# A graph network's attention layer and two convolutions moved to running sums over sorted edges

### What does this kernel compute?

```python
# layer 0: graph attention, 8 heads of 16
p = (x @ W_proj).reshape(N, H, F)
s = leaky_relu(sum(p * a_src, -1)[src] + sum(p * a_tgt, -1)[tgt], 0.2)
e = exp(s - max(s))
att = e / (segment_sum(e, tgt)[tgt] + EPS)
out = elu(segment_sum(p[src] * att[:, :, None], tgt) + x @ W_skip)
x = layernorm(x + out)
# layer 1: two convolutions, 64 hidden features
h = sigmoid(segment_sum((x @ w1)[src] * edge_weight, dst) + b1)
out = sigmoid(segment_sum((h @ w2)[src] * edge_weight, dst) + b2)
x = layernorm(x + out)
# layer 2: scores leaky_relu(x[seg] @ w_n + edge_emb @ w_e + b), softmax over seg, weighted sum, gelu
# layer 3: three steps of agg = segment_sum(edge_weight * (h @ W[i])[src], dst); h = gru(agg, h)
```

### Which lines change?

The attention layer and both convolutions take the form of the gated steps. A score pass goes over 98 node tiles (skip term, ELU, norm, first hidden rows, with no edge sum) and 49 slot tiles (rows of both ends gathered from `x`, projected, raw scores kept on chip). An attended pass makes running sums for the slots and issues the 196 entries and 196 look-ups that number them. A hidden pass does the first convolution for the slots and the second for the node tiles as if nothing came in; a last pass does the second for the slots and puts their rows over those of the node tiles. Two of the four zeroed tables are dropped. The scores of the second attention gather whole node rows in place of one score. In the gated steps 60 in place of 80 node tiles of the last step are mixed into the step before it; the last step's messages are gathered ahead, parked in DRAM and loaded from there; VectorE's order within a time step changes.

```diff
-    g.agg_hid = g.dram("agg_hid", [ZERO_ROWS, HID])
-    g.agg_hid2 = g.dram("agg_hid2", [ZERO_ROWS, HID])
...
+def scores_pass(g, x, dst, proj, e_sb):
+
+    nc, slots = g.nc, g.slots
+    g.x1 = g.dram("x1", [N, D])
+    g.hid = g.dram("hid", [N + EP, HID])
+    g.slot_x, g.slot_skip = g.dram("gat_slot_x", [EP, D]), g.dram("gat_slot_skip", [EP, D])
+    nodes = [Item("node", 0, t) for t in range(TILES)]
+    cells = [Item("slot", 0, t) for t in range(SLOT_TILES)]
...
+                def fetch(item):
+                    for e, idx in enumerate((dst.other_i, dst.key_i)):
+                        if item.t >= X:
+                            pool.wait_ge(*turned.this((("from", "to")[e], cells[item.t - X])))
+                            if e == 1:
+                                if x_kept.at(item) >= X:
+                                    pool.wait_ge(*x_kept.back(item, X))
+                        for j in range(NJ):
+                            pool.indirect_dma_start(
+                                out=end_of(e, item)[:, j, :], out_offset=None, in_=x,
+                                in_offset=bass.IndirectOffsetOnAxis(ap=idx[:, slots.column(item.t * NJ + j)], axis=0)).then_inc(*ends_there[e].inc(item, 16))
+
+                fetch(cells[0])
+                fetch(cells[1])
+                for time in times:
+                    item = at(time - 1)
+                    if item is not None and not item.slot:
+                        ln.power(pool, item)
+                    item = at(time)
+                    if item is not None and item.slot and item.t + 2 < SLOT_TILES:
+                        fetch(cells[item.t + 2])
...
+                def products(item):
+                    if item is None:
+                        return
+                    if not item.slot:
+                        pe.wait_ge(*copied.this(("x", item)))
+                        x_t = turned_of(("x", item))
+                        if summed.at(item) >= 1:
+                            pe.wait_ge(*summed.back(item, 1))
+                        for j in range(NJ):
+                            last = nc.tensor.matmul(skip_ps[:, j * D:(j + 1) * D], x_t[:, j * P:(j + 1) * P],
+                                                    g.w_skip[:, 0:D], start=True, stop=True)
+                        last.then_inc(*multiplied.inc(item))
+                        return
+                    if raw_there.at(item) >= 1:
+                        pe.wait_ge(*raw_there.back(item, 1))
+                    for job, out, weight in ((("from", item), from_ps, g.w_proj[:, 0:W]), (("to", item), to_ps, g.w_skip[:])):
+                        pe.wait_ge(*copied.this(job))
+                        x_t = turned_of(job)
+                        for j in range(NJ):
+                            last = nc.tensor.matmul(out[:, j // 2, (j % 2) * W:(j % 2 + 1) * W],
+                                                    x_t[:, j * P:(j + 1) * P], weight, start=True, stop=True)
+                    last.then_inc(*multiplied.inc(item))
...
+                def lows(item):
+                    v.wait_ge(*powered.this(item))
+                    v.wait_ge(*xin_there.this(item))
+                    if summed.at(item) >= 2:
+                        v.wait_ge(*summed.back(item, 2))
+                    k = lowered.at(item) % 2
+                    nc.vector.scalar_tensor_tensor(low[:, k, :], power[:, k, :], 1.0, rows_of(item),
+                                                               ALU.min, ALU.add).then_inc(*lowered.inc(item))
+
+                def sums(item):
+                    v.wait_ge(*lowered.this(item))
+                    if x1_kept.at(item) >= Y:
+                        v.wait_ge(*x1_kept.back(item, Y))
+                    if ln.done.at(item) >= Y:
+                        v.wait_ge(*turned.this(("y", nodes[ln.done.at(item) - Y])))
+                    nc.vector.scalar_tensor_tensor(y_of(item), skip_ps[:], 0.0, low[:, lowered.at(item) % 2, :],
+                                                              ALU.max, ALU.add).then_inc(*summed.inc(item))
+
+                def edges(item):
+                    v.wait_ge(*multiplied.this(item))
+                    w2 = lambda a: a[:, :, 0:2 * W].rearrange("p b (j w) -> p b j w", w=W)
+                    nc.vector.tensor_copy(
+                        proj[:, item.t].rearrange("p (b j) w -> p b j w", b=2), w2(from_ps)[:, :, :, 0:D]).then_inc(*from_there.inc(item))
+                    v.wait_ge(*skip_there.this(item))
+                    nc.vector.tensor_tensor(
+                        e_sb[:, item.t * NJ:(item.t + 1) * NJ, :].rearrange("p (b j) h -> p b j h", b=2),
+                        w2(from_ps)[:, :, :, D:W],
+                        skip[:, item.t % OUTS, :, D:W].rearrange("p (b j) h -> p b j h", b=2), ALU.add).then_inc(*raw_there.inc(item))
+
+                for time in times:
+                    old, older, item = at(time - 1), at(time - 2), at(time)
+                    if older is not None and not older.slot:
+                        ln.shifts(v, older)
+                    if old is not None and not old.slot:
+                        ln.averages(v, old)
+                    if item is not None and not item.slot:
+                        lows(item)
+                    if old is not None and not old.slot:
+                        ln.spread(v, old)
+                    if item is not None and not item.slot:
+                        sums(item)
+                        v.wait_ge(*summed.this(item))
+                        ln.moments(v, item, y_of(item))
+                    if item is not None and item.slot:
+                        edges(item)
...
+                b = 0
+                for time in times:
+                    if at(time - 3) is not None:
+                        ln.power(pool, at(time - 3))
+                    for u in range(8):
+                        if b < CH:
+                            slots.enter(pool, bound, b, named)
+                        elif b < 2 * CH:
+                            if b == CH:
+                                pool.wait_ge(named.sem, named.base + 16 * CH)
+                            slots.look_up(pool, b - CH, looked)
+                        b += 1
+                assert b >= 2 * CH
+                pool.wait_ge(looked.sem, looked.base + 16 * CH)
...
+                def weigh(item):
+                    if item is None:
+                        return
+                    rows = by_head(flat(proj[:, item.t]))
+                    exps = e_sb[:, item.t * NJ:(item.t + 1) * NJ, :].rearrange("p j h -> p (j h)")
+                    nc.vector.tensor_tensor(rows, rows, wide(exps), ALU.mult).then_inc(*weighed.inc(item))
+
+                def running(item, out, of, parts, done, there):
+                    k = item.t % SUMS
+                    v.wait_ge(*there.this(item))
+                    first = 0.0
+                    if item.t:
+                        if done.at(item) >= 1:
+                            v.wait_ge(*done.back(item, 1))
+                        first = out[:, 1 - k, NB - 1:NB]
+                    nc.vector.tensor_tensor_scan(out[:, k, :], goes_on[0:parts, item.t % MASKS, :], of, first,
+                                                          ALU.mult, ALU.add).then_inc(*done.inc(item))
+
...
+                for time in times:
+                    dens(at(time - 1))
+                    sums(at(time))
+                    rdens(at(time - 1))
+                    weigh(at(time + 1))
+                    means(at(time - 1))
+                    lows(at(time - 2))
+                    ts(at(time - 1))
+                    adds(at(time - 2))
+                    if at(time - 4) is not None:
+                        ln.shifts(v, at(time - 4))
+                    if at(time - 2) is not None:
+                        v.wait_ge(*added.this(at(time - 2)))
+                        ln.moments(v, at(time - 2), y_of(at(time - 2)))
+                        ln.averages(v, at(time - 2))
+                        ln.spread(v, at(time - 2))
...
+                for item in cells[0:G - 2]:
+                    fetch(item)
+                for time in times:
+                    if a_node(time - 2) is not None:
+                        ln.power(pool, a_node(time - 2))
+                    item = cell(time)
+                    if item is not None and item.t + G - 2 < SLOT_TILES:
+                        fetch(cells[item.t + G - 2])
+
...
+                for time in times:
+                    if a_node(time - 3) is not None:
+                        ln.shifts(v, a_node(time - 3))
+                    if a_node(time - 1) is not None:
+                        ln.averages(v, a_node(time - 1))
+                    if cell(time + 2) is not None:
+                        scale(cell(time + 2))
+                    if a_node(time) is not None:
+                        item = a_node(time)
+                        v.wait_ge(*y_there.this(item))
```

(174 more changed lines are left out.)

1394 lines of the change are left out of this document (877 added, 517 removed).

### What does the profiler show before the change?

One profiled execution on the slowest core, in us unless ns is written; L12 is line 12 of the kernel. 1 busy time (PEld: TensorE's weight loads), 2 busy tenths in 40 slices (PEclk: granted clock), 3 DMA queues, 4 the chain that ended last, 5 costly groups with the idle time before them and its releaser, 6 DMA issues. The chain is left out here.

```text
span 8585.6 us, 101871 instructions
## 1 busy us (share of the span) xinstructions
PE 4939.6 (58%) x19115; PEld 3368.4 (39%) x19115; DVE 4982.0 (58%) x18193; ACT 2967.7 (35%) x6054; POOL 4719.4 (55%) x4692
## 2 busy tenths in 40 slices
PE   6577710077774444445438537600399988887764
PEld 5556610045663333335325334400255533333332
DVE  3789910044882112236673274399777778877754
ACT  3023300012771001135301001188666655555422
POOL 0057837765556767745565574555666532222577
PEclk9988855555885555555555555555699999999877
DMA  6157752223771101157412322255566654454322
GB/s 210 51 186 232 227 117 55 57 68 89 187 187 33 22 20 23 22 142 142 102 41 70 111 50 58 83 191 190 168 202 204 195 164 156 157 158 137 108 75 62
DMA packets 875942, 1020.01 MB, mean 119 GB/s; under 512 B 271546, under 2 KB 527119, under 8 KB 874914
## 3 DMA queue, kind: packets, MB, share of 16 engines
q1 hardware_dynamic: 673746, 781.47, 31.6%
q0 software_dynamic: 145216, 158.58, 8.0%
q10 hardware_dynamic: 56720, 77.30, 2.6%
HBM read 555.10 MB, written 474.45 MB: 120 GB/s over the span
## 5 line engine op out<-in xcount | busy, mean ns | idle before, releaser
L1016 PE MATMUL pass_sum_ps<-pass_scaled,pass_same 128*128 128x136 f32 (+1 forms) x784 | 278.4, 474 | 883.2 <-DVE pass_carry L1000 709.2
L1045 ACT COPY pass_sums<-pass_sum_ps 128x129 f32<-128x129 f32 (+2 forms) x980 | 241.3, 246 | 1562.4 <-PE pass_sum_ps L1029 1528.9
L1029 PE MATMUL pass_sum_ps<-pass_sums,pass_carry 1*128 1x129 f32 (+2 forms) x1960 | 740.3, 479 | 48.4 <-ACT pass_sums L1045 48.4
L1016 PE MATMUL pass_sum_ps<-pass_rowbuf,pass_same 128*128 128x129 f32 (+1 forms) x1176 | 420.4, 475 | 430.3 <-DMA pass_rowbuf<-hid_a,pass_stage_gather 288.4
L1304 POOL TENSOR_TENSOR pass_ln_rstd<-pass_ln_ve,minus_half 128x4 f32<-128x4 f32 x294 | 331.9, 1129 | 560.2 <-DVE pass_ln_ve L1297 508.4
L2471 PE MATMUL pass_gate_ps<-pass_node_h,w_hid 128*128 128x512 f32 x1176 | 606.2, 641 | 41.5 <-ACT pass_new L2505 41.5
L2693 POOL DMA_INDIRECT pass_msgs<-h,slot_ref x392 | 408.2, 1041 | 320.4 <-PE pass_turn_ps L1262 164.0
L1029 PEld LDWEIGHTS pass_sum_ps<-pass_sums,pass_carry 1*128 1x128 f32 x1960 | 487.5, 308 | 243.0 <-issue 118.5
L2520 ACT ACTIVATE pass_new<-pass_new,b_in 128x512 f32<-128x512 f32 x441 | 317.8, 721 | 717.5 <-DVE pass_new L2590 383.0
L1016 PEld LDWEIGHTS pass_sum_ps<-pass_scaled,pass_same 128*128 128x128 f32 x784 | 193.1, 315 | 946.9 <-DVE pass_carry L1000 585.3
L951 POOL DMA_INDIRECT agg_dst<-pass_sums,pass_stage_scatter x392 | 409.6, 1045 | 268.4 <-ACT pass_sums L1045 134.6
(11 more groups left out here) (281 smaller groups left out, 14865.7 us busy)
## 6 DMA issues: line engine op xcount, KB each, us to landing
h<-pass_rows_out SPq DMA_DIRECT2D x294, 256.0 KB
pass_agg<-agg_dst SPq DMA_DIRECT2D x196, 272.0 KB
pass_xin<-in_x_dram SPq DMA_DIRECT2D x196, 256.0 KB
x<-pass_x_sb ACTq DMA_DIRECT2D x196, 256.0 KB
pass_xin<-x SPq DMA_DIRECT2D x196, 256.0 KB
pass_rows_in<-x SPq DMA_DIRECT2D x196, 256.0 KB
h_turned<-pass_node_new SPq DMA_DIRECT2D x196, 256.0 KB
pass_node_h<-h_turned SPq DMA_DIRECT2D x196, 256.0 KB
```

What stands on the lines that cost most here:

```text
L1016: nc.tensor.matmul(sum_ps[:, u, 0:wide], same[:, half, u, :], scaled[:, half, u, 0:wide], start=True, stop=False)
L1029: ins = nc.tensor.matmul(sum_ps[:, u, 0:wide], carry[0:1, half, u, :], prev, start=False, stop=True)
L1045: ins = nc.scalar.copy(sums[:, half, u, 0:wide], sum_ps[:, u, 0:wide])
```

### How long did it take before?

| what | us |
|---|---|
| median of 3 runs (8523.68 to 8529.4) | 8527.02 |
| profiled execution, its span | 8587.37, 8585.6 |
| projection of the attention layer | 10 to 270 |
| sort, sides and slots | 270 to 1255 |
| attention layer: scores, edge pass, finish pass | 1270 to 1744, to 2085, to 2640 |
| convolutions: edge pass, edge pass, finish pass | 2640 to 3140, to 3690, to 4205 |
| second attention: both ends, finish pass | 4205 to 5530, to 6130 |
| gated steps | 6130 to 8585 |

### Did it help?

The kernel now needs 12.6% less time.

| | before | after |
|---|---|---|
| median, us | 8525.35 (4 runs, 8519.68 to 8529.4) | 7454.09 (4 runs, 7450.15 to 7458.44) |
| ratio, 95% interval | 1 | 0.8744 (0.8729 to 0.8759) |
| span of the profiled execution, us | 8585.6 | 7453.4 |
| VectorE, GpSimd busy over the span | 58%, 55% | 67%, 59% |

The kernel is 1071 us shorter. The profiled execution of before took 60 us more than its median, so differences read off the two traces add up to 1132 us. In them the first operation of the sort comes at 49.4 us and no longer at 284.0 (235 us); the sort takes 850 us, to its last scatter, in place of 858; from there to the first copy of the gated steps 4331 us in place of 4996 (665); the gated steps 2223 in place of 2447 (224).

The account below looks back on a forecast made before the run. New passes were priced mainly by GpSimd's indirect issues, about 1.4 us each with gap. Savings of 775 us from layers, perhaps 15 from zeroing and some 90 from the gated tail led to 7640 us, range 7450 to 7900.

Parts of the forecast that it names:

- the layers: Projection and three layers ahead of the gated steps: 3195 us removed, new passes and constants 2420 us, a saving of 775 us.
- zeroing that is dropped: Zeroing of tables no longer done: a saving of perhaps 15 us.
- the gated steps: Tail of the gated steps: with gathers moved ahead, VectorE's 9 us per tile replace 11.6, some 90 us saved.
- The reason given for the old passes: Old passes, 1270 to 4205 us: no engine full; sums, carries and GpSimd's scatters wait for one another chunk by chunk.
- The layers' four new passes: Passes replacing the old layers, priced mainly by GpSimd's issues: score 740 us, attended 620, hidden 440, second layer 610.
- constants: Constants, counted in the new layers' sum of 2420 us: 10 us.
- the scores of the second attention: Attention scores: they stay at GpSimd's issues, 285 us for 196, with no change.
- The way to slower: Single skip bank serialises engines: score pass doubles, three other passes half as long again, 4035 us, ending at 9260; slower 0.04.

### Why the time came out as it did

The kernel became 1071 us faster, and the forecast had been 887 us faster, at 7640 us: 775 from the layers, about 15 from zeroing that is dropped, and some 90 from the gated steps. The main cause of the outcome: GpSimd issues the layers' indirect DMAs one after the other, and in the layers' new form it waits far less between them for other engines. With the gated steps of before put back whole and all else left in its new form, the kernel took 7687.6 us, so the layers are worth 838 of the 1071 us. By the traces, GpSimd's waiting for other engines fell from 827 of 3195 us to 209 of 2327; some 57 of these 618 us are not the change's, as with the same finish passes another kernel waited 325.1 us there for variances in place of 382.5. It fell because the projection (260 us, with no GpSimd work in it) and the two finish passes (of some 500 us each, with 382.5 us of waiting for variances) no longer stand as passes of their own but run beside the gathers. The issues themselves fell from 1568 to 1372, and GpSimd's work with the gaps behind issues by 250 us. Runs show what the layers are worth together, and that GpSimd's issues set the new score pass and the old convolutions' edge passes; for the other passes it is read off the trace alone.

The measured 7454 us lies at the lower end of the forecast's range, 7450 to 7900, 4 us inside it. That it lies inside is luck: 104 us of the gain come from two parts of the change that had no price in the sum.

Point by point:

- **The reason given for the old passes was wrong where it was tried.** The prediction said that in the old edge passes "sums, carries and GpSimd's scatters wait for one another chunk by chunk". The kernel before without the carry product in the two convolutions' edge passes took 8492.3 us, 34 less, though TensorE's busy time in each fell from 240 to 91 us. What held them was GpSimd: in the second, 392 gathers and scatters of about 1.0 us and 0.3 us of gap make 404 + 118 = 522 of 538 us. "No engine is full" was a misreading of a busy column that leaves those gaps out. In the attention layer's edge pass it may hold: there GpSimd, with its gaps, was occupied for 274 of 341 us and waited 53.4 us for sums, and this was not tried. The mistake did little to the sum, since the old passes' times were taken whole, and the new ones were priced by issues anyway.
- **The layers' four new passes** (scores, attended sums, first hidden rows, second layer) were put at 740, 620, 440 and 610 us and took 652, 662, 429 and 584. That GpSimd sets the score pass is shown by reading one of its two gathered operands with plain loads: the period of a slot tile fell from 12.81 to 11.45 us and the kernel to 7386.3 us. It was put too high mostly because an issue was priced with its gap at 1.4 us and measured 0.97 + 0.29 us. The attended pass was put too low mostly because its entries and look-ups of single numbers took 1.16 to 1.19 us on average, where 1.07 had been read for the same entries before. Together the passes are 83 us shorter than forecast. The dropped zeroing gave 8 us, not 15, and constants took some 25, not 10: the sort starts 235 us earlier, with 260 us of projection gone.
- **The gated steps were mis-sized, 90 us forecast and 234 measured, and their mechanism was only half seen.** The forecast was that gathers moved ahead leave VectorE's 9 us for a slot tile in place of 11.6. That sum was wrong in itself: 2.6 us on 49 slot tiles are 127 us and not 90, and VectorE's busy time in the stretch it was read from, 138.37 of 220 us, is 7.3 us a tile. In the new trace a slot tile takes 6.95 us, with VectorE 98% busy and GpSimd without any gap but those of its issues; which of the two would set it alone was not tried. Yet the tail, from the last rows stored for the last step to the end, shrank only from 680.7 to 653.2 us, as its 392 issues stay and GpSimd is still full, and as it has 20 node tiles more. The gain lies ahead of it: the middle stage, between the end of the first step and the tail, went from 1101.5 to 921.1 us. Two parts of the change that the forecast had not priced made it. With 80 node tiles of the last step mixed into that stage in place of 60, it takes 1016.0 us, and with the old order of VectorE 1000.1. Undone one at a time, the mix costs 82 us of the kernel, the order 113, and the parking (the last step's gathers ahead, kept in DRAM) 130. Parking makes the room: with the gathers left in place, GpSimd idled for 142 us in the node tiles at the start of the tail, and the 20 node tiles shifted there were paid in full, as that tail took 776.7 us, against 681.1 with all three gated changes undone and 20 node tiles fewer in it.
- **What was forecast not to change did not:** the scores of the second attention took 285 us before and 280 after, though they now fetch whole rows of 512 bytes in place of one number.
- **The way to slower did not occur.** A single bank for the skip sums was to serialise the score pass to twice its time; the pass took 652 us, less than the 740 forecast. With fewer gathers it runs at 11.45 us a tile, and that this is near the 11.3 estimated for TensorE's small products proves nothing, as TensorE is busy for only 217.59 of 300 us there. The four times given for that way, twice 740 and half as much again on 620, 440 and 610, add up to 3985 us and not to 4035.

### What carries over to other kernels?

Count indirect issues, add the gap behind each to its busy time, and compare that with the stage: a busy column of 75% (404 of 538 us) was a full queue here. Where a queue is full, neither faster sums nor smaller rows help; fewer issues do, or other engines' work moved beside it, and a part of the kernel in which that queue stands idle is the first thing to look for. Before pricing a shift of work between stages, name the full engine of each: 20 tiles were worth 95 us where TensorE and VectorE were full, and 23 where GpSimd was.

### What did the runs show of the hardware?

An indirect issue of 128 rows did not get cheaper with smaller rows: its median was 0.94 to 0.95 us for 512-byte rows in the score pass, 0.96 us for 256-byte rows of the hidden table, and 0.95 to 0.97 us for single numbers. The single numbers' mean is higher, 1.16 to 1.19 us, because 49 of these 392 issues took 1.3 us or more, one of them 3.0; what lengthened those was not tried. The Trainium skill, "Perfetto Trace Analysis", section "DMA Instruction — SWDGE (GPSIMD)", says that the end the profiler shows for such a DMA is the end of descriptor writing, not the arrival of the data. The trace agrees: for the last step's gathers the issue has a median of 1.04 us, and the median time from issue to landing is 3.6 us.

In the gated steps about one issue in four takes 1.3 to 1.5 us in place of 0.94 to 1.05, as do 47 of the 196 that put the last step's rows in place. In the last pass of the layers, where issues follow each other as closely, 4 of 392 take 1.3 us or more; what sets the two apart was not tried. Powers lengthen as well: the 128x8 power took 2.05 us where the last step's slot tiles follow each other every 6.95 us and VectorE is 98% busy, and 1.69 in the kernel with the gathers in place. That VectorE's traffic lengthens them is a guess that no run here separates.
